# Sums of matrix powers moved from VectorE to TensorE, and next inputs loaded into the preparation's memory

## The chip, the cores and the metric

The kernel runs on one core of a Trainium2 chip. A core has five engines with instruction streams of their own: TensorE (matrix products and transposes, written PE in the profile), VectorE (DVE), ScalarE (ACT), GpSimd (POOL) and SyncE (SP), which here only issues transfers. They meet through semaphores. The metric is the time of the whole kernel on the device in microseconds (us), as the median of several runs.

## The reference

`x` has 16 batches of 512 nodes with 128 features, `adj` is a 512 x 512 row-normalised adjacency matrix. Four layers follow each other, each as `x = layernorm(x + layer(x))`:

```python
# layer 0: two graph convolutions
h = relu(x @ w1_loop + adj @ (x @ w1_neigh) + b1)
h = relu(h @ w2_loop + adj @ (h @ w2_neigh) + b2);  out = (x + h) * 0.5
# layer 1: 8 Euler steps
h = x @ fc_in_w.T + fc_in_b
alph = sigmoid(alpha_train)[:, None];  w_eff = w * clip(d, 0, 1) @ w.T
for _ in range(8):
    h = h + 0.125 * (alph * 0.5 * (adj @ h - h) + h @ w_eff - h + x)
# layer 2: x and its multiples by row sums of adj and of softmax(relu(nv1 @ nv2)), concatenated, @ W + b
# layer 3: attention along 256 edges (gather of the two ends, segment softmax, scatter), @ W_out.T
```

## The kernel before

The 16 batches are worked on in four groups of four. Two streams, `s` = 0 and 1, each have their own buffers and their own four PSUM banks; a group is a turn of a stream, so groups 0 and 1 are turn 0 and groups 2 and 3 are turn 1. Every stage of a group is a function that runs on several engines. The order in which an engine goes through the stages of all groups is written out by hand in `own_order`, one list for each engine: `1.l2.2` there is stage `l2`, part 2, of group 1, and `w.r3` is stage `r3` of the preparation. An engine works its list strictly in order, and waits by semaphore for what each stage needs.

Products with 32-bit accuracy are made of parts: a matrix is split into a high part, mostly copied by ScalarE, and a low part, the difference, made by VectorE or GpSimd; the tile names end in H and L. Scaled copies of the states are made by ScalarE.

The eight Euler steps are not run one by one. A step is linear: with L the part along the nodes and V the part along the features (V is 0.875 I + 0.125 w_eff), eight steps are a sum of binomial terms over powers of V. So a group needs `neigh1`, `conv1`, `pair2`, `neigh2` (layer 0), its statistics (`stats.0`, `norm.0`), `step1`, `step2` (two applications of L), `tz` and `lot` (transposes and products with nine matrices Q) and `giant1`, `giant2` (products with R, the node matrix). Then come `t2` and `l2.0` to `l2.3` (layer 2), `norm.2`, and layer 3: `x3` writes the state to DRAM and gathers its rows by GpSimd's indirect transfers, VectorE adds the two halves (L1310), and `gather`, `qv`, `score`, `spread`, `wout`, `scatter` follow, with VectorE's scans and a reciprocal between `score` and `spread`; then `norm.3` and the store. `awake` is a few products whose result nobody reads.

The preparation (`w.` stages) makes the constant matrices, woven into the first turn. It splits the adjacency matrix into b_hi and b_lo (`adj`, `low`, `lowt`), checks whether b_lo is all zero (`chk`: then the products with it are skipped), makes V (`v`), the row sums (`rowsum`), and L (`lmat`), its second and third states (`r2`, `r3`) and R, the transpose of the last (`rt`). `pw0`, `pw1` and `pw2` make the powers of V, V^2 to V^8, on TensorE, and ScalarE keeps them, times binomials, in VC. `sums` makes SV, the sums of powers, by 28 additions on VectorE over constants that GpSimd made (`sv`, L583). `end` multiplies VC and SV by the input matrix FCN and a centring matrix to get Q (L1380, from `w_q`). Memory of stream 1 and the tiles VC, SV and FJV (together `late`) hold the preparation's data.

The input of group 2 is loaded by SyncE in `norm` of group 0, once its buffer X has been read for the last time (step `y3`), and so for group 3. ScalarE's stage `x0` makes its high part, `triple` multiplies X by 3 for the residual sum, and `t0` does the high part of its transpose.

Lines that the profile names: L613 is GpSimd's low part, L636 its inverse square root, L687 every plain copy of ScalarE, L919 and L1206 or L1209 the normalisation on ScalarE and VectorE, L1191 the statistics, L1380 every product that `products` issues, L1435 the first four products with the adjacency matrix in `r2` and `r3`, L1590 the same in a group's stages, L1461 the transposes of `rt`, L1558 `awake`, L1580 transposes of `t1` and `t2`, L1717 transposes of `gather`, L1299 to L1304 the sums of `l2`, L1328 to L1344 the scans.

## Time and profile before

| what | value |
|---|---|
| median of 3 runs | 685.09 us (684.54 to 687.49) |
| the profiled execution's own time | 684.92 us |
| its span, first to last instruction | 683.1 us |
| TensorE busy | 572.6 us (84%) |
| VectorE busy | 461.0 us (67%) |
| ScalarE busy | 341.0 us (50%) |
| GpSimd busy | 226.6 us (33%) |
| mean granted clock of TensorE | 0.93 |

The profile is of one execution. The time of a run holds the span and some 1.8 us around it. Busy time of an engine is the union of its instructions; a matmul's end is modelled and matmuls overlap. The time of one stage has to be read from the order of time, by engine, where each row says how long the engine was idle before it and which instruction ended that.

### The profile page before, as it was taken

How to read it: one execution, taken by the hardware profiler on the slowest of the kernel's cores; microseconds unless marked ns; L12 is line 12 of the kernel's file. 1: busy time of each engine (PE TensorE's matmuls, PEld its weight loads, DVE VectorE, ACT ScalarE, POOL GpSimd, SP SyncE). 2: the span in 40 equal slices, each digit the busy share in tenths (PEclk: the TensorE clock that was granted, in tenths of full speed). 3: DMA queues.
4: the chain of work that ended last, by engine and by line, in shares of the span. 5: the costliest groups of instructions: out<-in, count | busy, mean ns of one | idle time of the engine just before them, and what ended most of it. 6: DMA issues, size and time to landing. Idle time of an engine off the chain costs nothing.

```text
span 683.1 us, 9229 instructions
## 1 busy us (share of the span) xinstructions
PE 572.6 (84%) x2958; PEld 488.7 (72%) x2958; DVE 461.0 (67%) x1256; ACT 341.0 (50%) x805; POOL 226.6 (33%) x223
## 2 busy tenths in 40 slices
...
DMA packets 28549, 24.60 MB, mean 36 GB/s; under 512 B 3786, under 2 KB 22730, under 8 KB 28500
## 3 DMA queue, kind: packets, MB, share of 16 engines
...
## 4 chain that ended last, share of the span: by engine, by line
PE 61%; DVE 24%; ACT 6%; POOL 4%; issue 3%; DMA 1%; SPq 0%; ACTq 0%; DVEq 0%; POOLq 0%
PE bank L1380 32%; PE bank L1687 12%; DVE stats L1191 6%; PE bank L1604 5%; PE bank L1603 4%; PE bank L1580 2%; PE bank L1590 2%; ACT XF L919 2%; PE bank L1660 2%; POOL small L636 2%; DVE XF L1284 1%; ACT ZH L687 1%; DVE XF L1243 1%; DVE XF L1238 1%; POOL ZL L613 1%
## 5 line engine op out<-in xcount | busy, mean ns | idle before, releaser
L613 POOL TENSOR_TENSOR ZL<-XF,ZH 128x512 fp32r<-128x512 f32 x64 | 82.7, 1326 | 150.8 <-ACT ZH L687 150.8
L636 POOL TENSOR_TENSOR small<-small,minus_half 128x8 f32<-128x8 f32 x32 | 54.9, 1716 | 201.7 <-DVE small L1184 201.7
L919 ACT ACTIVATE XF<-XF,small 128x128 f32<-128x128 f32 x128 | 52.1, 485 | 81.6 <-POOL small L638 54.4
L687 ACT ACTIVATE ZH<-bank 128x128 fp32r<-128x128 f32 (+1 forms) x112 | 35.3, 321 | 97.4 <-PE bank L1380 96.8
L1163 DVE TENSOR_TENSOR ZL<-bank,ZH 128x128 fp32r<-128x128 f32 (+1 forms) x112 | 37.9, 346 | 68.1 <-ACT XF L687 59.2
L1380 PE MATMUL bank<-QH,YR 128*128 128x384 f32 x256 | 75.9, 337 | 0.0
L1604 PE MATMUL bank<-ZL,BTH 128*128 128x512 f32 x192 | 71.3, 402 | 0.0
L1603 PE MATMUL bank<-ZH,BTH 128*128 128x512 f32 x144 | 58.4, 406 | 1.4 <-POOL ZL L613 1.1
L1191 DVE BATCH_NORM_STATS2 stats<-XF 128x6 f32<-128x128 f32 x256 | 55.9, 281 | 2.2
L1687 PE MATMUL bank<-ZH,RH 128*128 128x512 f32 x128 | 51.1, 399 | 2.2 <-POOL ZL L613 1.7
L1687 PE MATMUL bank<-ZH,RL 128*128 128x512 f32 x128 | 50.7, 396 | 0.0
L1687 PE MATMUL bank<-ZL,RH 128*128 128x512 f32 x128 | 50.6, 396 | 0.0
L1380 PEld LDWEIGHTS bank<-QH,YR 128*128 128x128 f32 x256 | 47.3, 188 | 0.0
L1380 PE MATMUL bank<-VH,TH 128*128 128x384 f32 (+1 forms) x128 | 41.0, 320 | 7.2 <-ACT Z L687 6.3
L687 ACT ACTIVATE TH<-bank 128x512 fp32r<-128x512 f32 x48 | 25.5, 602 | 38.5 <-PE bank L1580 26.7
L687 ACT ACTIVATE ZH<-XF 128x512 fp32r<-128x512 f32 x64 | 37.5, 628 | 14.0 <-PE bank L1687 14.0
L1604 PEld LDWEIGHTS bank<-ZL,BTH 128*128 128x128 f32 x192 | 37.2, 194 | 8.9
L1380 PE MATMUL bank<-QL,YR 128*128 128x384 f32 x128 | 43.2, 337 | 0.0
L1380 PE MATMUL bank<-VL,TH 128*128 128x384 f32 (+1 forms) x128 | 40.4, 315 | 0.0
L1380 PE MATMUL bank<-VH,TL 128*128 128x384 f32 (+1 forms) x128 | 40.2, 314 | 0.0
L687 ACT ACTIVATE Y<-bank 128x256 f32<-128x256 f32 (+1 forms) x97 | 35.1, 419 | 9.6 <-PE bank L1380 6.3
L1603 PEld LDWEIGHTS bank<-ZH,BTH 128*128 128x128 f32 x144 | 27.8, 193 | 9.8 <-issue 2.3
...
## 6 DMA issues: line engine op xcount, KB each, us to landing
...
Z<-x_rows,ends_at POOLq DMA_INDIRECT x16, 3.6
...
```

The costliest lines, as they stand in the source:

```text
L613: g.tensor_tensor(lo, whole, raw(hi), ALU.subtract).then_inc(pool_done[s], 1)
L636: g.tensor_tensor(sm[:, 6, :], sm[:, 5, :], minus_half[:, :], ALU.pow).then_inc(pool_done[s], 1)
L687: return A.activation(out_, in_, ACT.Copy, **more)
L919: A.activation(to[s][:, a, b, :], src[s][:, a, b, :], ACT.Identity, bias=sm[:, 0, at_c:at_c + 1], scale=sm[:, 6, at_c:at_c + 1]).then_inc( ...
L1163: ins = (v.tensor_tensor(lo, part, raw(hi), ALU.subtract) if shift is None else v.scalar_tensor_tensor(lo, part, shift, raw(hi), ALU.add, ...
L1191: v.bn_stats(stats[s][:, a * GB + b, :], src[s][:, a, b, :]).then_inc(dve_done[s], 1)
L1380: last = T.matmul(out_, lhs_t, rhs, start=n == 0, stop=n == len(terms) - 1)
L1580: last = T.transpose(bank[s][b][:, block_of(a)], X[s][:, a, b, :], ident[:, :])
L1590: T.matmul(bank[s][a][:, :], *operands(a, 0, BTH, ZH), start=True, stop=False)
L1603: T.matmul(bank[s][a][:, :], *operands(a, m, BTH, ZH), start=False, stop=False)
L1604: last = T.matmul(bank[s][a][:, :], *operands(a, m, BTH, ZL), start=False, stop=m == NB - 1)
L1687: last = T.matmul(bank[s][a][:, :], lhs_t, rhs, start=m == 0 and i == 0, stop=m == NB - 1 and i == 2)
```

## The change

It has four parts.

The sums. V is written as I - U. GpSimd makes U and U times 0.125 (`u`), and the products of `pw1` get a third, U U. The sums SV are then made by TensorE, two at a time, in four stages `s0` to `s3` of five, five, five and three products of 128 x 128, each from the pair before and from VC; ScalarE copies each pair from PSUM. `s0` stands behind `0.pair2`, `s1` to `s3` around `r3` and `rt`, which move from ahead of `0.pair2` to behind `0.neigh2`. VectorE's 28 additions and GpSimd's eight constants go.

The scalings. b_lo's scaling by 1/r and the scaling of the adjacency matrix by c (with a new column `c_pos`) are done by ScalarE, four copies of 128 x 512 each. The mean for FCN is taken by ScalarE in a copy, FCN is made by GpSimd, and CENTRE, 0.875 I and 0.125 I are made by GpSimd at the start. `low_sum` now follows all of b_lo.

The next input. Groups 2 and 3 are loaded into `x_next`, which is the memory of `late`, in a stage `load` of their own: for group 2 once the preparation has left that memory, for group 3 once group 2's `triple` has read it. `x0` and `triple` read from there; `triple` now also waits for `y3` of the group before.

The lists. All six orders are redrawn. Besides the stages above: `w.pw0` ahead of `0.neigh1` on TensorE; `0.conv1` ahead of `w.pw1`; `0.t2` and `0.l2.0`, `0.l2.1` ahead of `1.lot.0`; `2.t0` behind `1.l2.3` on ScalarE; `1.x3` and `1.gather` ahead of `2.norm.0` on VectorE; all of `2.l2` ahead of `3.lot.1`; `2.gather` ahead of `3.giant2`, `2.qv` ahead of `3.t2` and `2.score` behind `3.l2.3`.

```diff
-        power = scratch("F1", [EULER_STEPS - 1, D])
+        power = scratch("F1", [EULER_STEPS, D])
+        U, U_DT = scratch("F1", [D]), scratch("F1", [D])
+        V2, V34_UU, UU, V58 = power[:, 0:1, :], power[:, 1:4, :], power[:, 3, :], power[:, 4:8, :]
+        x_next = scratch("late", [NB * GB, D]).rearrange("p (a b) d -> p a b d", a=NB)
...
+        sum_bank = [w_bank[1]] + [bank[0][bank_of("step1", i)] for i in range(1, 4)]
...  (tensor, before and after, cut to what moves)
-  w.adj w.low w.chk w.v 0.neigh1 w.pw0 w.r2 w.pw1 0.conv1 w.pw2 w.r3 w.rt 0.pair2 0.neigh2 1.neigh1 0.step1 1.awake.7 0.t1 1.conv1 0.step2
+  w.adj w.low w.chk w.v w.pw0 0.neigh1 w.r2 0.conv1 w.pw1 w.pw2 0.pair2 w.s0 0.neigh2 w.s1 w.r3 w.s2 w.rt w.s3 1.neigh1 0.step1 0.t1 1.awake.7 1.conv1 0.step2
-  1.tz.0 0.t2 1.tz.1 1.lot.0 1.tz.2 0.l2.0 0.l2.1 0.l2.2 0.l2.3 1.lot.1
+  1.tz.0 0.t2 1.tz.1 0.l2.0 0.l2.1 1.lot.0 1.tz.2 0.l2.2 0.l2.3 1.lot.1
-  2.neigh2 1.gather 2.awake.5 1.qv 1.score 2.step1
+  2.neigh2 1.gather 1.qv 1.score 2.awake.5 2.step1
-  3.lot.0 3.tz.2 2.t2 3.lot.1 3.tz.3 3.lot.2 3.lot.3 2.l2.0 2.l2.1 2.l2.2 3.giant1 2.l2.3 3.giant2 3.t2 3.l2.0 3.l2.1 3.l2.2 3.l2.3 2.gather 2.qv 2.score 2.spread
+  3.lot.0 2.t2 3.tz.2 2.l2.0 2.l2.1 2.l2.2 2.l2.3 3.lot.1 3.tz.3 3.lot.2 3.lot.3 3.giant1 2.gather 3.giant2 2.qv 3.t2 3.l2.0 3.l2.1 3.l2.2 3.l2.3 2.score 2.spread
...  (scalar, the same way)
-  0.t0 0.neigh1 w.pw0 w.r2 w.pw1 0.conv1 0.triple w.pw2 w.rt 0.pair2 1.x0 0.norm.0 1.t0 0.split1
+  0.t0 w.pw0 0.neigh1 w.r2 0.conv1 0.triple 0.pair2 w.pw1 w.pw2 w.s0 w.s1 w.s2 w.rt w.s3 1.x0 0.norm.0 0.split1 1.t0
-  1.l2.0 1.l2.1 0.norm.3 2.x0 2.t0 1.l2.2 1.l2.3 2.neigh1
+  1.l2.0 1.l2.1 0.norm.3 2.x0 1.l2.2 1.l2.3 2.t0 2.neigh1
-  1.norm.2 2.norm.0 2.split1 1.gather 1.qv 1.score
+  1.norm.2 2.norm.0 1.gather 1.qv 2.split1 1.score
...  (vector, the same way)
-  0.neigh1 w.r2 w.pw1 w.pw2 w.r3 0.pair2 w.rt 0.neigh2 0.norm.0 w.sums 1.t0
+  0.neigh1 w.r2 w.pw1 w.pw2 0.pair2 0.neigh2 w.r3 w.rt 0.norm.0 1.t0
-  1.l2.0 1.l2.1 0.norm.3 2.t0 1.l2.2 2.neigh1 1.l2.3 2.pair2 1.norm.2 2.neigh2 2.norm.0 1.x3 1.gather 1.qv
+  1.l2.0 1.l2.1 1.l2.2 0.norm.3 2.t0 2.neigh1 1.l2.3 2.pair2 1.norm.2 2.neigh2 1.x3 1.gather 2.norm.0 1.qv
...  (gpsimd and sync, the same way)
-  2.stats.1 3.split3 2.stats.2 3.stats.1 2.x3
+  2.stats.1 2.stats.2 2.x3 3.split3 3.stats.1
-  0.x3 0.qv 0.norm.3 1.x3
+  0.x3 2.load 0.qv 0.norm.3 3.load 1.x3
...
+            def next_x(turn, s):
+                if s == 0:
+                    sync.wait_ge(w_dve_done, after(w_dve_steps, 0, "log_in"))
+                    sync.wait_ge(w_pool_done, after(w_pool_steps, 0, "one_hot"))
+                else:
+                    sync.wait_ge(act_done[0], after(act_steps, turn, "x_3", NB - 1))
+                load(s, turn * STREAMS + s)
...  (scalar)
             def w_low():
                 for a in range(NB):
-                    ac.wait_ge(w_dve_done, after(w_dve_steps, 0, "b_lo", a))
+                    ac.wait_ge(w_dve_done, after(w_dve_steps, 0, "rest", a))
+                    copy(b_lo[:, a, :], b_lo[:, a, :], scale=r_inv[:, a:a + 1]).then_inc(w_act_done, 1)
...
             def w_lmat():
+                ac.wait_ge(w_dve_done, after(w_dve_steps, 0, "w_by_d"))
+                ac.wait_ge(w_act_done, after(w_act_steps, 0, "b_lo_t", NB - 1))
+                for a in range(NB):
+                    copy(l_whole[:, a, :], adj_sb[:, a, :], scale=c_pos[:, a:a + 1]).then_inc(w_act_done, 1)
...  (vector)
-            def w_sums():
-                nonlocal n
-                dv.wait_ge(w_pool_done, after(w_pool_steps, 0, "sv", EULER_STEPS - 1))
-                dv.wait_ge(w_dve_done, after(w_dve_steps, 0, "v8"))
-                for p in range(1, EULER_STEPS):
-                    if p > 1:
-                        dv.wait_ge(dve_chain, n)
-                    v_p = V if p == 1 else power[:, p - 2, :]
-                    for k in range(EULER_STEPS - p):
-                        v.scalar_tensor_tensor(SV[:, k, :], v_p, DT * comb(k + p, k), SV[:, k, :],
-                                               ALU.mult, ALU.add).then_inc(dve_chain, 1)
...  (tensor)
+            def w_sums(i):
+                k = EULER_STEPS - 1 - 2 * i
+                dt_ident = SV[:, EULER_STEPS - 1, :]
+                if i == 0:
+                    pt.wait_ge(w_dve_done, after(w_dve_steps, 0, "v8"))
+                    pt.wait_ge(w_act_done, after(w_act_steps, 0, "c2", 1))
+                else:
+                    done, steps, what, j = reader("step1", i)
+                    pt.wait_ge(done[0], after(steps, 0, what, j))
+                    pt.wait_ge(w_act_done, max(after(w_act_steps, 0, f"s{i - 1}", 0),
+                                               after(w_act_steps, 0, *(("c4", 1) if i == 1 else ("c8", 2 * i - 3)))))
+                first, second = sum_bank[i][:, D:2 * D], sum_bank[i][:, 0:D]
+                if i == 3:
+                    last = products(second, [(U, SV[:, 1, :]), (dt_ident, VC[:, 1, :]), (ident[:, :], ident[:, :])])
+                else:
+                    products(first, [(U, SV[:, k, :]), (dt_ident, VC[:, k, :])])
+                    last = products(second, [(UU, SV[:, k, :]), (U_DT, VC[:, k, :]), (dt_ident, VC[:, k - 1, :])])
+                last.then_inc(w_pe_done, 1)
```

## Rows read from the trace of the kernel before

**Rows 1.** The page, busy time of the engines, us and share of the span.
```profile
PE 572.6 (84%) x2958; PEld 488.7 (72%) x2958; DVE 461.0 (67%) x1256; ACT 341.0 (50%) x805; POOL 226.6 (33%) x223
```

**Rows 2.** TensorE's waits: what waited for whom, us in total, times, longest.
```profile
PE bank L1380 <- DVE XF L1344: 14.8, 2, 8.8
...
PE bank L1380 <- DVE TL L1163: 6.9, 4, 5.7
PE bank L1380 <- ACT Z L687: 6.3, 1, 6.3
```

**Rows 3.** TensorE in order of time, 28 to 115: start, us, operation, idle before.
```profile
30.49 1.20 PE L1435 MATMUL bank<-ZH,BTH 128*128 128x512 f32 x4 [0.45 <-DVE XF L1087]
...
45.22 0.38 PE L1380 MATMUL bank<-FJV,XF 128*128 128x128 f32 x2
45.44 0.81 PE L1380 MATMUL bank<-XF 128*128 128x384 f32 x2
47.03 1.20 PE L1435 MATMUL bank<-ZH,BTH 128*128 128x512 f32 x4 [0.78 <-DVE XF L1096]
...
54.61 1.91 PE L1461 MATMUL bank<-ident,L__56 128*128 128x128 f32 x16
...
63.27 1.17 PE L1590 MATMUL bank<-ZH,BTH 128*128 128x512 f32 x4 [1.09 <-DVE ZL L1163]
...
85.67 2.05 PE L1590 MATMUL bank<-ZH,BTH 128*128 128x512 f32 x4 [7.23 <-POOL ZL L613]
...
94.96 1.77 PE L1558 MATMUL bank<-BTH 128*128 128x512 f32 x7
...
105.22 1.10 PE L1590 MATMUL bank<-ZH,BTH 128*128 128x512 f32 x4
```

**Rows 4.** TensorE in order of time, 364 to 390.
```profile
376.38 3.32 PE L1717 MATMUL bank<-ident,Z 128*128 128x128 f32 x16 [11.43 <-DVE Z L1310]
...
387.95 1.20 PE L1590 MATMUL bank<-ZH,BTH 128*128 128x512 f32 x4
```

**Rows 5.** TensorE in order of time, 580 to 684.
```profile
589.95 3.67 PE L1580 MATMUL bank<-ident,XF 128*128 128x128 f32 x16 [8.96 <-ACT XF L919]
...
637.69 2.38 PE L1717 MATMUL bank<-ident,Z 128*128 128x128 f32 x16
```

**Rows 6.** One stretch: length, busy PE, PEld, DVE, ACT, POOL, granted clock, DMA.
```profile
82.30:89.10 6.80, 3.43 (x8) 2.79 (x9) 6.70 (x14) 5.75 (x11) 4.98 (x4) 0.50 0.00 0
```

**Rows 7.** ScalarE: a group of 0 to 50 (busy, mean ns), then order of time.
```profile
L723 ACT ACTIVATE L__56<-Z,cols 128x512 f32<-128x512 f32 x4 | 2.9, 712 | 0.0
...
322.99 2.18 ACT L687 ACTIVATE ZH<-XF 128x512 fp32r<-128x512 f32 x4
...
620.98 1.49 ACT L687 ACTIVATE Y<-bank 128x256 f32<-128x256 f32 x5 [0.90 <-PE bank L1380]
```

**Rows 8.** VectorE: a group of 80 to 93, then order of time.
```profile
L1109 DVE SCALAR_TENSOR_TENSOR SV<-XF,SV 128x128 f32<-128x128 f32 x21 | 9.0, 485 | 0.2
...
343.95 1.78 DVE L1300 SCALAR_TENSOR_TENSOR Y<-Y,cols 128x512 f32<-128x512 f32 x1
374.94 1.29 DVE L1310 TENSOR_TENSOR Z<-Z 128x512 f32<-128x512 f32 x2
598.68 0.75 DVE L1300 SCALAR_TENSOR_TENSOR Z<-Z,cols 128x512 f32<-128x512 f32 x1
617.04 2.13 DVE L1209 TENSOR_SCALAR XF<-XF,small 128x128 f32<-128x128 f32 x8
624.42 0.68 DVE L1328 TENSOR_TENSOR_SCAN XF<-edge,bank 16x256 f32<-16x256 f32 x1 [2.60 <-PE bank L1380]
```

**Rows 9.** GpSimd's indirect gathers in order of time; the page's us to landing.
```profile
368.29 0.94 POOL L662 DMA_INDIRECT Z<-x_rows,ends_at  x1 [0.30 <-issue]
...
626.19 0.95 POOL L662 DMA_INDIRECT Z<-x_rows,ends_at  x1 [0.30 <-issue]
...
Z<-x_rows,ends_at POOLq DMA_INDIRECT x16, 3.6
```

More of the change, by code:

```diff
@@ L1 @@
 from contextlib import ExitStack
+from functools import partial
 from math import comb
```

238 lines of the change are left out of this document (129 added, 109 removed).

## The prediction

> **What bounds the kernel.** Read the page first. TensorE is busy for 572.6 us, 84% of the span; VectorE has 461.0, ScalarE 341.0 [rows 1]. So most of the span is TensorE's own work, which this change does not shorten, and the time lies in the stretches in which TensorE stands still. The view of TensorE's waits names them [rows 2], and its order of time says where they are: 7.23 us ahead of the first `0.step1` [rows 3], 6.3 us inside `1.l2.2` [rows 2], 11.43 us ahead of `1.gather` [rows 4], 8.96 us ahead of `3.t2` [rows 5], 5.7 us ahead of `2.qv`, and 14.8 us in two stretches while VectorE computes the scores' scans [rows 2]. Idle time costs twice: in 82.3 to 89.1 the granted clock is 0.50, that is 1.2 of 2.4 GHz, just after the 7.23 us of idleness, and the first four products of `0.step1` take 2.05 us where those of `0.neigh2`, at full clock, take 1.17 [rows 3, 6].
>
> **Preparation, the head.** Two sets of four 128x512 scalings by a column leave VectorE. On ScalarE one takes 0.71 us [rows 7], and in a row of them the next starts some 0.1 before the last ends, so ScalarE gets about 8 x 0.61 = 4.9 us and the mean's copy, some 0.3. VectorE is not what the head waits for afterwards; ScalarE is: its chain is the four transposed copies (to 11.6), `b_lo` 2.4, `low_sum` 3.0, BTL 2.0, the copies of `w.v`, `x0` 2.2, `row_sum` 3.0, `l_off` 2.4, then eight at 0.58 for `l_hi` and the scaled copy. That ends near 31.6, and VectorE's last low part near 32.3, where `w.r2` began at 30.49 [rows 3]. TensorE meets the same time by itself, as `w.pw0` now stands ahead of `0.neigh1` and holds it until V is there (some 22.7 for 20.3). Cost: +2.
>
> **Preparation, the body.** `w.r3` and `w.rt` leave the place ahead of `0.pair2` for the place behind `0.neigh2`. From the start of `w.r3` to the end of `w.rt` is 47.03 to 56.5, 9.5 us [rows 3]. `0.pair2` can't take all of it: ScalarE finishes `w.r2` near 45 and the hidden layer near 49.7, POOL's low parts of it (1.25 each) near 51.2, and ScalarE's `0.triple` (2.2) stands ahead of its copies, so VectorE walks the eight pieces at 0.7 each from 52 to 57.7. `0.neigh2` starts near 57.9, not 63.27: 5.4 earlier. Behind it TensorE does `neigh2` 7.6, `s1`, `r3` 7.6, `s2`, `rt` 1.9, `s3`, `1.neigh1` 7.6. The eighteen products of the sums are new: one of 128 columns follows the next within 0.22 us [rows 3], so 4.0 us, 2.9 of them behind `neigh2`. `1.neigh1` also waits: VectorE's four low parts of R (2.5) end near 80, and ScalarE can only begin `1.x0` behind `w.s3`, near 79, with POOL 1.3 behind. So `1.neigh1` runs 80.3 to 87.9 and `0.step1` starts near 88.3, 2.6 later than the 85.67 of before, at full clock.
>
> What VectorE loses comes back here. Its 28 additions took 10.7 us from 80.82, 9.0 of them for 21 at 0.485 [rows 8], ahead of `1.t0`, `1.neigh1` and `0.step1`'s sums; on TensorE they were covered by `0.step1` at half clock and the seven idle products of `awake` (94.96 to 96.7). After the change `0.step1` ends near 95.9, 0.9 later than the 94.96 at which `awake` began, `0.t1` follows at once, `awake` and `1.conv1` follow it, and `0.step2` starts near 105.3, where it was 105.22 [rows 3]. I take the preparation as **0**. Its bounds: +3.5 if `1.neigh1` waits as computed and nothing of the 10.7 helps; -5 if TensorE is never idle between 48 and 105 (7.2 of idleness and 1.7 for the clock, less 4.0 of products).
>
> **Turn 0 and its end.** `0.t2` and `0.l2` move ahead of `1.lot.0`. TensorE has no idleness worth naming there; I count **0**, one either way. The next input is now loaded ahead of `0.qv`. By itself it gains nothing: ScalarE's `2.x0` starts at 322.99 with no idle time in its row, right behind `0.norm.3` [rows 7], so the transfer from `in_x` was not what it waited for. What gains is that `2.t0` no longer stands ahead of `1.l2.2`, whose banks TensorE waits for 6.3 us [rows 2]: its four copies are those of `2.x0` in size, 2.18 us [rows 7], less 0.1 of overlap; with 0.4 for the half clock that followed the wait, **-2.5**. If the wait is not reached in time, VectorE's `2.t0` and `0.norm.3` are late next, with 3 us to spare before `2.neigh1`.
>
> VectorE now sums the gathered rows ahead of `2.norm.0`. The last gather is issued at 368.29 and lands some 3.6 later, near 372 [rows 9]; the sums ran at 374.94 [rows 8] and TensorE started at 376.38 [rows 4]. It can now start at 373.3. But ScalarE's order still has `2.norm.0` (to 375.6) ahead of the copies of `1.gather`, so `1.qv` starts near 376.8 for 381.5, ScalarE gives its eight copies ahead of `2.split1`, and the scores wait for VectorE's `2.norm.0`. `1.score` ends near 385.7, `awake` adds 1.2, `2.step1` starts near 386.9 for 387.95 [rows 4]: **-1.1**.
>
> A cost in this stretch shows in rows: VectorE's products with two inputs in SBUF take 1.78 us at 343.95, while POOL works, and 0.75 at 598.68, while it doesn't [rows 8]. `1.l2.2` now meets the last microsecond of POOL's `2.x0`. The Trainium skill's page SBUF — State Buffer, section Who interferes with whom, says that a VectorE instruction with two SBUF inputs contends with a GpSimd instruction that reads SBUF; by that rule, with which the two rows agree, all four sums double, some 3 us more. The sum above stands without it, since VectorE has those 3 us.
>
> **The end.** `2.l2.3` moves ahead of `3.giant1` and `2.gather` takes its place ahead of `3.giant2`. Sixteen transposes cost 1.75 us at full clock, more than the 0.9 of idleness that went with `l2.3`; with POOL's first low part 0.4 late, `3.giant2` ends **+1.3** later. From its end (580.99) `3.t2` still waits for `3.norm.1`, 8.96 us [rows 5]. `2.qv` (2.9) now lies in that wait, but its copies on ScalarE, eight in some 2.9 us (five in 1.49 [rows 7]), stand ahead of `3.t2`'s; TensorE's slow transposes hide half of it, so `3.l2` starts 1.6 and ends 1.2 later. Then `2.gather`, the 5.7 us of waiting behind it [rows 2] and `2.qv` are gone and `2.score` follows at once. VectorE, however, has `3.norm.2` ahead of the scans: it ends at 619.17 [rows 8], and 1.2 later is 620.4, where the scans began at 624.42 [rows 8]. 4.0 earlier; `2.spread` and `2.wout` follow as before, and `3.gather` starts 3.9 earlier than 637.69 [rows 5]. The gathered rows allow it: last issue at 626.19, landed 3.6 later, +1.2, sums 1.3: 632.3. Behind `3.gather` the order of all engines is as it was (45.4 us to the end). Net **-2.6**; bounds -5 (the gathered rows set the time) and +1 (the scans gain nothing).
>
> **Sum.** 0 + 0 - 2.5 - 1.1 - 2.6 = -6.2 on the profiled execution's 684.92 us: 678.7. It stands 0.17 below the median of the runs shown, so no correction. What a measurement of this kernel tells from no change is about 0.5%, 681.7 to 688.5.
>
> **Rivals.** (a) Preparation pays. TensorE hardly idles there and its clock stays at the upper level; ScalarE's chain has more air than I gave it. For it: only 7.23 us of TensorE's idleness has to be filled and 9.5 us of work is brought there [rows 3]. Then -5: 673.7. The Trainium skill's page TensorE: Matmul & The Clock Gate, section HAM oscillation — how this bites in real kernels, warns against idle stretches of TensorE because the clock falls after them; by that rule, which the 0.50 stretch bears out, this closing pays beyond its idleness. (b) The end doesn't pay: ScalarE's copies of `2.qv` delay `3.t2` in full and the scans stay behind `3.norm.2`; net +1 instead of -2.6: 682. (c) The preload does not do what it says and the reordering at the turn's end brings nothing either, as another wait takes over in `1.l2.2` (VectorE's sums, doubled by POOL): 3.6 less, 682. (d) Slower: the moved `r3` and `rt` are not covered. One mechanism: `1.x0` waits on ScalarE behind `w.s3`, so 9.5 + 4.0 us on TensorE lie in the path between `0.neigh2` and `0.step1` while `0.norm.0` is held behind `w.rt`. 13.5 less the 5.4 that `neigh2` gained is 8.1, the head's 2 on top, and nothing won behind: 678.7 + 10 = 689. It decides from where `0.step2` starts later than 115 (105.2, +6.2 and the 3.4 of the margin).
>
> **Chances.** My forecast 0.45, own range 675 to 681; (a) 0.25; (b) 0.13; (c) 0.10; (d) 0.07. The range takes in (a) to (c) and their bounds: 671 to 684. Faster by over 0.5%: 0.45 + 0.25 + a third of (b) and (c) = 0.77; within: 0.17; slower: 0.06.
>
> **What would show it.** `w.r2` starting near 32; `0.neigh2` near 58; `0.step1` near 88 without a low clock; `0.step2` near 105; no wait over 4.5 us in `1.l2`; `1.gather` waiting some 8 us; `2.qv` between `3.giant2` and `3.t2`; the scans 37 to 40 us behind `3.giant2`, and 45 us from `3.gather` to the end. Wrong if `0.step2` moves by over 4 us, or `3.gather` keeps its distance to `3.giant2`.

## The result and the profile after

The changed kernel takes **683.28 us** (median of 10 runs, 681.33 to 684.49); the kernel before, beside it, 686.25 (684.54 to 687.49). The ratio is 0.9961, 95% interval 0.995 to 0.9973: 3.0 us or 0.4% less, inside the 0.5% that the prediction called no change. The forecast was 678.7, 6.2 less. The profiled execution took 684.49, span 682.2; it is the slowest of the ten. A second profile of the same kernel has a span of 680.5.

The page of the changed kernel, busy time of the engines [rows 1]:
```profile
PE 582.2 (85%) x2996; PEld 494.2 (72%) x2996; DVE 449.2 (66%) x1214; ACT 344.8 (51%) x819; POOL 224.9 (33%) x223
```
VectorE has 11.8 us less, TensorE 9.6 more, the 18 products of the sums among it. TensorE's waits in the changed kernel (us in total, times, longest) [rows 2]:
```profile
PE bank L1400 <- DVE XF L1364: 21.9, 2, 13.1
...
PE bank L1765 <- DVE Z L1330: 7.8, 1, 7.8
PE bank L1628 <- ACT XF L966: 6.1, 1, 6.1
PE bank L1400 <- ACT Z L716: 4.7, 2, 4.3
```
The 6.3 of `1.l2.2` is 4.3, the 11.43 ahead of `1.gather` 7.8, the 8.96 ahead of `3.t2` 6.1, the 5.7 ahead of `2.qv` is gone, and 7 us more are waited for the scans (21.9 for 14.8). So the waits moved as forecast, and only half of the time came.

TensorE in order of time in the preparation, changed kernel (start, us, operation, idle before) [rows 3]:
```profile
34.10 1.20 PE L1455 MATMUL bank<-ZH,BTH 128*128 128x512 f32 x4 [1.29 <-DVE XF L1123]
...
58.80 1.17 PE L1638 MATMUL bank<-ZH,BTH 128*128 128x512 f32 x4 [0.19 <-DVE ZL L1183]
...
81.04 1.68 PE L1638 MATMUL bank<-BTH,ZH 128*128 128x512 f32 x4 [2.43 <-ACT ZH L716]
...
90.26 1.10 PE L1638 MATMUL bank<-ZH,BTH 128*128 128x512 f32 x4
...
106.70 1.09 PE L1638 MATMUL bank<-ZH,BTH 128*128 128x512 f32 x4
```
`w.r2` starts at 34.10 (forecast 32), `0.neigh2` at 58.80 (58), `1.neigh1` at 81.04 (80.3), `0.step1` at 90.26 (88), `0.step2` at 106.70 (105.3). About 1 us of each is the execution's: the adjacency landed at 6.8 for 5.8, and in the profile of the kernel before with other lists it landed at 6.9 as well. New is the wait of 2.43 us ahead of `1.neigh1` and the clock behind it.

TensorE at the turn's end, changed kernel [rows 4]:
```profile
373.76 3.64 PE L1765 MATMUL bank<-ident,Z 128*128 128x128 f32 x16 [7.76 <-DVE Z L1330]
378.25 0.55 PE L1400 MATMUL bank<-TH,gH 128*128 128x256 f32 x1 [0.84 <-DVE TL L1183]
...
383.97 1.89 PE L1400 MATMUL bank<-Y,a_pad 128*16 128x256 f32 x8 [1.02 <-ACT Y L716]
...
386.31 1.43 PE L1604 MATMUL bank<-BTH 128*128 128x512 f32 x5
387.58 1.10 PE L1638 MATMUL bank<-ZH,BTH 128*128 128x512 f32 x4
...
390.61 0.47 PE L1651 MATMUL bank<-ZH,BTH 128*128 128x512 f32 x1 [0.53 <-POOL ZL L642]
```
`1.gather` starts at 373.76 for 376.38, though the turn was entered 1.3 late (`0.wout` at 303.98 for 302.67): 3.9 us are won. `1.score` keeps 2.9 of them, `2.step1`, at 387.58 for 387.95, 1.7, and `2.lot.0` 0.7. Almost all of the 3.9 comes from the earlier sums of the gathered rows. The 2.1 us that the wait of `1.l2.2` got shorter are gone before that. VectorE's first product of `2.neigh1` and TensorE's first of `2.pair2`, kernel before and then changed kernel:
```profile
337.81 0.68 DVE L1221 TENSOR_TENSOR Y<-bank,r_row 128x512 f32<-128x512 f32 x1
...
348.72 0.36 PE L1380 MATMUL bank<-w2H,TH 128*128 128x256 f32 x1 [0.78 <-ACT Y L821]
```
```profile
339.61 1.88 DVE L1241 TENSOR_TENSOR Y<-bank,r_row 128x512 f32<-128x512 f32 x3
...
350.51 0.36 PE L1400 MATMUL bank<-w2H,TH 128*128 128x256 f32 x1 [1.76 <-POOL TL L642]
```
Counted from the start of `0.wout`, VectorE gets to `2.neigh1` at 35.14 before, at 35.63 in this profile and at 35.14 in the second one. From 4 us behind `0.wout` to there VectorE's rows show no idle time over 0.2 us in any of the three. GpSimd's eight low parts hang on it by way of ScalarE's copies. They end at 48.9 before, at 48.9 and 48.5 after, and TensorE waits for them. `2.neigh2` starts at 54.58 before, 54.34 and 54.15 after: 0.2 to 0.4 us of the 2.1 are left.

TensorE in the last part, changed kernel [rows 5]:
```profile
571.02 1.91 PE L1765 MATMUL bank<-ident,Z 128*128 128x128 f32 x16
...
573.35 0.47 PE L1735 MATMUL bank<-ZH,RH 128*128 128x512 f32 x1 [0.41 <-POOL ZL L642]
...
593.75 3.48 PE L1628 MATMUL bank<-ident,XF 128*128 128x128 f32 x16 [6.13 <-ACT XF L966]
...
612.60 1.90 PE L1400 MATMUL bank<-Y,a_pad 128*16 128x256 f32 x8
...
628.18 3.78 PE L1400 MATMUL bank<-XF,head_of 16*128 16x256 f32 x8 [13.15 <-DVE XF L1364]
631.88 3.78 PE L1400 MATMUL bank<-w_out,Y 128*128 128x128 f32 x16
635.46 3.08 PE L1765 MATMUL bank<-ident,Z 128*128 128x128 f32 x16
```
And VectorE's scans there [rows 8], which begin when `3.norm.2` ends and not when `2.score` does (615.03):
```profile
621.17 1.11 DVE L1229 TENSOR_SCALAR XF<-XF,small 128x128 f32<-128x128 f32 x4 [0.76 <-POOL small L665]
622.20 0.67 DVE L1348 TENSOR_TENSOR_SCAN XF<-edge,bank 16x256 f32<-16x256 f32 x1
```

**Stretches.** Since each execution has its own chance delays, the runs below are read by stretches of TensorE, each from one profile. Each number is the difference of two starts in the order of time: TensorE's first instruction (7.61 before); the transposes of `0.tz` (117.75 before); `0.wout` (302.67); `2.lot.0` (417.25); `3.lot.0` (513.54); `3.giant2` (569.63); `2.spread` (630.41); `3.scatter` (666.87); the end.
```
                          prep   turn 0  turn's  groups  3.lot.0  to 2.   to 3.    to the
                                         end     2, 3    giant2   spread  scatter  end
before                   110.14  184.92  114.58   96.29   56.09   60.78   36.45   16.26
changed                  110.63  184.76  113.90   97.82   57.65   54.83   36.67   17.35
changed, again           110.44  184.21  115.25   97.75   57.64   54.85   35.73   16.26
e1  tail as before       112.43  184.73  115.41   97.95   55.70   60.63   35.35   16.27
e2  turn as before       112.57  185.21  114.44   97.97   57.75   54.85   36.08   16.27
e3  groups as before     110.83  185.02  113.81   96.41   57.86   56.04   36.70   17.35
e4  prep, preload only   110.59  185.09  114.79   96.40   55.94   60.76   36.45   16.26
e5  before, new orders   110.47  185.04  114.61   97.87   57.44   56.30   35.44   16.26
e6  load as before       110.55  184.76  116.44   97.90   57.66   54.83   35.47   16.27
e7  awake at 1.gather    110.48  184.55  115.52   97.86   57.75   54.83   35.69   16.27
e8  awake in the tail    110.41  184.18  115.30   97.91   57.64   62.88   32.48   16.26
e9  no awake, 2.step1    110.82  184.98  113.89   97.86   57.98   54.87   36.61   17.26
e10 awake in the scans   112.59  184.87  115.47   97.88   57.65   54.84   32.87   16.27
e11 awake in all         112.50  184.72  114.32   97.86   57.66   56.40   31.67   16.26
e12 split1 first         110.43  184.29  117.36   97.95   57.76   56.13   36.72   17.35
e13 awake at 1.neigh1    110.40  184.61  115.41   97.90   57.99   54.86   35.40   16.27
e14 best                 110.55  184.93  113.66   96.31   57.88   56.34   33.60   17.36
e15 best and turn        110.59  184.65  113.73   96.30   57.86   56.13   34.39   16.26
e16 before, new tail     110.17  184.69  114.71   96.29   57.45   54.87   36.61   17.23
e17 and awake            110.15  184.42  115.19   96.42   57.57   56.80   32.75   16.27
```

### The profile page after: what moved, and what is told of

It is laid out like the page before. It is cut to its first block, busy times and chain, and to the rows that moved or that the text cites. A ratio compares the mean times of both kernels' runs of the same rounds, so it can differ in the third digit from the quotient of the medians.

```text
span 682.2 us, 9288 instructions
## 1 busy us (share of the span) xinstructions
PE 582.2 (85%) x2996; PEld 494.2 (72%) x2996; DVE 449.2 (66%) x1214; ACT 344.8 (51%) x819; POOL 224.9 (33%) x223
## 4 chain that ended last, share of the span: by engine, by line
PE 56%; DVE 27%; ACT 8%; POOL 4%; issue 3%; DMA 1%; SPq 0%; ACTq 0%; DVEq 0%; POOLq 0%
PE bank L1400 26%; PE bank L1735 12%; DVE stats L1211 7%; PE bank L1652 5%; PE bank L1651 4%; POOL ZL L642 3%; PE bank L1628 2%; ACT ZH L716 2%; PE bank L1638 2%; DVE XF L1304 1%; PE bank L1708 1%; DVE XF L1324 1%; DVE XF L1380 1%; DVE XF L1263 1%; DVE XF L1258 1%
## 5 line engine op out<-in xcount | busy, mean ns | idle before, releaser
L642 POOL TENSOR_TENSOR ZL<-XF,ZH 128x512 fp32r<-128x512 f32 x56 | 71.6, 1311 | 90.2 <-ACT ZH L716 90.2
L716 ACT ACTIVATE ZH<-XF 128x512 fp32r<-128x512 f32 x56 | 33.4, 636 | 15.1 <-PE bank L1735 13.9
```

Source lines behind the costliest of these rows:

```text
L642: g.tensor_tensor(lo, whole, raw(hi), ALU.subtract).then_inc(pool_done[s], 1)
L716: return A.activation(out_, in_, ACT.Copy, **more)
```

## The experiments

Medians are of 6 to 12 runs, taken beside runs of the kernel before (its medians 685.2 to 686.5); the interval of a ratio, about 0.0015 to 0.002 either way, is 1 to 1.4 us, so the stretches say where and the medians how much.

**e1, the last part as before.** All lists from `3.tz.1` on:
```
-3.lot.0 2.t2 3.tz.2 2.l2.0 .. 2.l2.3 3.lot.1 .. 3.giant1 2.gather 3.giant2 2.qv 3.t2 3.l2.0 .. 3.l2.3 2.score
+3.lot.0 3.tz.2 2.t2 3.lot.1 .. 2.l2.2 3.giant1 2.l2.3 3.giant2 3.t2 3.l2.0 .. 3.l2.3 2.gather 2.qv 2.score
```


> The changed kernel with the last part of its lists (from 3.tz.1 to the end, and POOL's from 2.stats.1) in the order of the kernel before; all else is the changed kernel. By the two traces this part entered 2.15 us late (TensorE's 3.tz at 513.47 for 511.31) and left 0.9 us early, so the order won about 3.0: this kernel takes 683.3 + 3.0 = 686.3 (ratio to the kernel before 1.000). By the term of the prediction it won 2.6: 685.9. Rival (b) of the prediction: the order of the end wins nothing, what was won came from elsewhere: 683 or less.

687.49, ratio 1.0012 (0.9998 to 1.0027). The order is worth 3.5 us, with some 1.3 either way; rival (b) falls. The stretches: `3.giant2` 1.9 earlier, `2.spread` 5.8 later than with the new order.

**e2, the turn's end as before.**
```
ScalarE  -2.x0 1.l2.2 1.l2.3 2.t0 .. 2.norm.0 1.gather 1.qv 2.split1
         +2.x0 2.t0 1.l2.2 1.l2.3 .. 2.norm.0 2.split1 1.gather 1.qv
VectorE  -1.l2.2 0.norm.3 2.t0 2.neigh1 1.l2.3 .. 1.x3 1.gather 2.norm.0
         +0.norm.3 2.t0 1.l2.2 2.neigh1 1.l2.3 .. 2.norm.0 1.x3 1.gather
TensorE  -1.gather 1.qv 1.score 2.awake.5     +1.gather 2.awake.5 1.qv 1.score
```


> The changed kernel with the turn's end (ScalarE from 0.norm.3, VectorE from 1.l2.1, to 1.score, and TensorE's awake ahead of 1.qv) in the order of the kernel before, the preload kept. By the prediction this part was worth 2.5 + 1.1 = 3.6: this kernel then takes 686.9. By the two traces it was worth 0.7 only (1.3 late at 1.t2, 0.64 late behind 2.step2), because the 2.6 us won at 1.gather were lost again ahead of 2.step1: 684.0. Rival: the order wins nothing at all: 683.3.

685.51, ratio 0.9989 (0.9971 to 1.0007): 1.9 us above the changed kernel by the ratios, with an interval of 0.4 to 3.4. Its preparation fell on the value 112.57 in the profile. Its stretch of the turn's end is 114.44. Over all profiles the old order has 114.4 to 115.2 (five, mean 114.7). The new one, with the preload and without further edits there, has 113.7 to 113.9 in three and 115.25 to 115.5 in five (mean 114.8), and 114.6 without the preload (e5): by these it wins nothing. Median and stretches don't agree here; the forecast 3.6 lies just outside the one and far outside the other.

**e3, groups 2 and 3 as before.**
```
-2.lot.0 2.tz.2 3.neigh1 2.lot.1 3.conv1 2.tz.3 2.lot.2 3.pair2 3.neigh2 2.lot.3 2.giant1
+2.lot.0 2.tz.2 3.neigh1 3.conv1 2.lot.1 3.pair2 2.tz.3 2.lot.2 3.neigh2 2.lot.3 2.giant1
```


> The changed kernel with the interleaving of groups 2 and 3 (3.neigh1 to 2.giant1: 3.conv1 and 3.pair2 against 2.lot.1 and 2.tz.3, VectorE's 2.tz.2 and 2.tz.3) in the order of the kernel before. Theory from the two traces: the new order costs 1.5 us (2.tz 0.64 late, 2.giant1 2.15 late, a new wait of 1.16 us at 457.4 ahead of 3.neigh2 for VectorE), and nothing behind takes it back: this kernel takes 681.8. Rival, the prediction, which counted this order at nothing: 683.3. Second rival: the delay is absorbed in the 6.1 us wait ahead of 3.t2: also 683.3, with 2.giant1 earlier and 3.t2 where it was.

683.85, ratio 0.9967 (0.9951 to 0.9982). The stretch is 96.41 for 97.82, the 1.5 expected. The changed kernel (first row) and this one (second), TensorE at the first products of `3.neigh2`:
```profile
458.56 1.16 PE L1638 MATMUL bank<-ZH,BTH 128*128 128x512 f32 x4 [1.16 <-DVE ZL L1183]
```
```profile
457.87 1.08 PE L1642 MATMUL bank<-ZH,BTH 128*128 128x512 f32 x4
```
The new order puts `3.pair2` straight ahead of `3.neigh2`, so TensorE stands still for VectorE's low parts; the old one had `2.tz.3` and `2.lot.2` between them. But `3.t2` and `3.l2`, 0.5 earlier, then lay in a longer stretch at the low clock. Of these three rows (length, busy PE, PEld, DVE, ACT, POOL, granted clock) the first is this kernel's, the others the changed kernel's:
```profile
590.80:601.10 10.30, 7.26 (x29) 6.83 (x30) 5.46 (x14) 7.13 (x20) 1.37 (x2) 0.50 0.00 0
```
```profile
590.10:596.90 6.80, 3.15 (x15) 3.10 (x16) 4.14 (x17) 4.49 (x15) 1.87 (x2) 0.50 0.00 0
596.90:601.10 4.20, 3.37 (x21) 2.74 (x20) 2.48 (x4) 3.40 (x9) 0.00 (x0) 1.00 0.00 0
```
1.2 of the 1.5 went there in this execution, and the median shows no gain. The second rival (absorbed in the wait ahead of `3.t2`) is wrong in its place, since that wait stayed 6.13, and near the truth in its sum.

**e4, the preparation and the preload alone.** All four reordered parts behind the preparation as before.
```
-TensorE, ScalarE, VectorE, POOL: the new order from 1.tz.0 on
+the order of the kernel before
```


> The changed preparation and the preload alone: all four reordered parts behind the preparation (0.t2/0.l2, the turn's end, groups 2 and 3, the last part) in the order of the kernel before. By the prediction the preparation and the preload are worth 0: 686.2. By the trace, TensorE's w.end lies 1.5 late, 0.97 of it from the landing of the adjacency that differs from run to run: 686.8. Rival (a) of the prediction, the preparation pays 5 us: 681.3. Rival: the preload costs, as 1 MB more is moved while POOL, the spills or the gathers want the memory: over 688.

687.02, ratio 1.0012 (0.9997 to 1.0028): +0.8. Rival (a), 5 us less, falls: this is 5 to 7 us away from it.

**e5, the kernel before with the new orders.** The complement.
```
-the kernel before's lists from 1.tz.0 on
+the changed kernel's (without 2.load and 3.load)
```


> The kernel before, its preparation and its loads untouched, with the four reordered parts of the changed kernel (0.t2/0.l2, the turn's end, groups 2 and 3, the last part): the complement of the run with the preparation and the preload alone. If the parts add up, this is 683.3 - 0.8 = 682.5 (ratio 0.995): the new orders win 3.7 and the preparation costs 0.8. By the terms of the prediction the orders win 6.2 and the preparation nothing: 680.0 (0.991). Rival: the orders need the preload (the load behind 0.norm.3 then lands too late for 2.x0 ahead of 1.l2.2): 686 or more, with 2.x0 waiting for x. In its profile, TensorE's first transposes at 7.6 as before, and the last adjacency block landing at 5.8, would say that the 1 us of the changed preparation's start is its own; 6.8 and 8.6 that it is the execution's.

683.4, ratio 0.9963 (0.9949 to 0.9978): 2.5 us, the whole change's gain within the interval. Its first transposes start at 8.73 and the adjacency lands at 6.93, so that microsecond is not the new preparation's. `2.x0` did not wait for its input.

**e6, the load as before.**
```
-return X[s][:, a, :, :] if turn == 0 else x_next[:, a, :, :]
+return X[s][:, a, :, :]
+        if turn < TURNS - 1:   # in norm.3, behind y3
+            load(s, turn * STREAMS + (STREAMS + s))
```


> The changed kernel, but the next groups' input is loaded behind the last normalisation into X, as before, and not ahead into the preparation's memory. The prediction gave the preload 0 of itself: 683.3 (0.996), with the input landing about a microsecond ahead of 2.x0. Rival (the preload is what pays): 2.x0 waits for the input and 1.l2.2 for its copies, 686 (1.000). Second rival, the preload costs, because it moves 1 MB while the spills and gathers of x run: 682 or less (0.994).

685.6, ratio 0.9995 (0.998 to 1.0011): 2.3 us above the changed kernel, 1.0 to 3.6. The prediction's 0 is at least doubtful. The profile shows a way: the last block landed at 325.82, ScalarE's `2.x0` waited 0.62 for it, `1.l2.2` waited 5.00 for 4.26 and the turn's end took 116.44. In e5, with the same load, it landed at 324.30, 0.33 ahead of `2.x0`, and cost nothing; in the kernel before at 322.31, 0.68 ahead. So the late load has a margin of under a microsecond that not every execution keeps, and the preload looks like an insurance rather than a gain of its own. The longer wait is 0.7 of the 2.3; the rest stays open.

**e7, idle products ahead of `1.gather`.**
```
-2.neigh2 1.gather 1.qv
+2.neigh2 1.awake.28 1.gather 1.qv
```


> The changed kernel with 28 idle products of 512 columns on TensorE in the 7.8 us of waiting ahead of 1.gather. Theory: the turn's end gave back what it won because TensorE's clock is low there (368.2 to 381.8, 1.gather and 1.qv take 3.65 and 4.69 us at 0.5 for 2.0 and 3.1 at full clock): then 1.qv ends some 2.5 us earlier and 2.step1 starts 2 earlier: 681.3 (0.993). Rival: 2.step1 waits for POOL's low parts of 2.split1, behind ScalarE's eight copies; these end when 1.qv ends, so of 2.5 at most 1.6 arrives: 682. Second rival: it wins nothing (683.3), as the scores' copies or the gathers set the time.

682.82, ratio 0.9952 (0.9931 to 0.9973): nothing that can be told from the changed kernel. `1.qv` did run at full clock, but the low stretch came later, 383.7 to 390.5, over the scores and the products of `awake` behind them, and `2.step1` started 5.9 behind `1.score`.

**e8, idle products in the last part, first try.**
```
-2.qv 3.t2 .. 2.score 2.spread .. 3.score 3.spread
+2.qv 3.awake.22 3.t2 .. 2.score 2.awake.44 2.spread .. 3.score 3.awake.26 3.spread
```


> The changed kernel with idle products on TensorE in the three long waits of the last part: 22 ahead of 3.t2 (6.1 us), 44 ahead of 2.spread (13.2 us), 26 ahead of 3.spread (8.8 us). Theory: TensorE's clock, low in 617.4 to 637.8 and 651.5 to 668.6, is what makes 2.spread, 2.wout and 3.gather take 10.1 us and 3.spread to 3.scatter 12; at full clock 2.spread and 2.wout take 3.8 for 7.3. What hangs on the chain is about 3 us behind 2.spread, 3 behind 3.spread, 1 at 3.t2: 677 (0.987). Rival: ScalarE and VectorE pace these stretches by their copies, and only 1 to 2 us arrive: 681.5 (0.9935). Second rival: the products themselves delay the work they stand ahead of, by up to 0.4 us each: 684.

688.52, ratio 1.0039 (1.0025 to 1.0054): 5.3 slower. TensorE, this kernel:
```profile
624.87 12.19 PE L1609 MATMUL bank<-BTH 128*128 128x512 f32 x44 [8.97 <-DVE XF L1359]
636.99 1.99 PE L1405 MATMUL bank<-XF,head_of 16*128 16x256 f32 x8
638.91 2.05 PE L1405 MATMUL bank<-w_out,Y 128*128 128x128 f32 x16
640.80 1.93 PE L1770 MATMUL bank<-ident,Z 128*128 128x128 f32 x16
```
The idle products write into the bank of the scores, so they waited for a scan to read it (8.97), and then ran past the scans' end. None of the three accounts fits: not the clock's gain, not 0.4 for a product. But the rows behind them price the clock: spread 1.99 for 3.78, `2.wout` 2.05 for 3.78. The 22 ahead of `3.t2` closed the wait and won nothing: `3.l2` started 4.3 behind `3.t2` as in the changed kernel, with a wait of 2.01 for VectorE's low parts.

**The changed kernel again.**
```
(no edit)
```


> The changed kernel once more, in the same call as the next three, to measure them against it on the same chip and to get a second profile of it. Expected: 683.3 (ratio 0.996). If TensorE's time between 1.score and 2.step1 is 3.6 us as in its first profile, the five runs with the same order and about 6 us were the exception; if it is about 6, the first profile was. The adjacency in the first profile landed at 6.8 for 5.8: if it does so here too, that and not the new preparation is its late start.

683.14, ratio 0.9956 (0.994 to 0.9972). Its turn's end is the other kind:
```profile
382.26 2.96 PE L1404 MATMUL bank<-Y,a_pad 128*16 128x256 f32 x8 [2.12 <-DVE Y L1343]
...
386.12 2.50 PE L1608 MATMUL bank<-BTH 128*128 128x512 f32 x5
388.42 1.70 PE L1642 MATMUL bank<-ZH,BTH 128*128 128x512 f32 x4
```
```profile
382.90:389.70 6.80, 6.80 (x17) 3.53 (x15) 2.89 (x5) 3.68 (x7) 4.31 (x4) 0.50 0.23 73
```
`1.score` starts 0.7 earlier in the turn than in the first profile, and `2.step1`, behind eight products of the scores at 2.96 for 1.89 and five idle ones at 2.50 for 1.43, is 1.85 later. Both kinds come from one program: the low stretch lies over `1.gather` and `1.qv`, or over the scores and `awake`.

**e9, no idle products ahead of `2.step1`.**
```
-1.score 2.awake.5 2.step1
+1.score 2.step1
```


> The changed kernel without the five idle products that now stand between 1.score and 2.step1. Theory: in five of seven profiles with the new order the clock is at 0.5 from 1.score on (383 to 390), the five products take 2.5 us there, on the path, and 2.step1 starts 6.1 us behind 1.score for 3.6: without them it starts 1.4 to 2.5 earlier: 681.5 (0.9933). Rival: POOL's low parts of 2.split1, begun at 382 to 384 at 1.25 us each, hold 2.step1 anyway, and nothing arrives: 683.3.

683.66, ratio 0.9962 (0.9948 to 0.9977): nothing. `2.step1` starts 1.1 earlier and then waits 0.91 and 0.53 for POOL's low parts; `2.lot.0` comes out at the same 113.89. The rival holds, at least for this kind of execution.

**e10, idle products in the scans, without that wait.**
```
-2.score 2.spread .. 3.score 3.spread
+2.score 3.awake.48 2.spread .. 3.score 3.idle.30 3.spread
+def idle(turn, s, n):
+    pt.wait_ge(dve_done[0], after(dve_steps, TURNS - 1, "y3", NB - 1))
+    for _ in range(n):
+        T.matmul(bank[0][0][:, :], BTH[:, 0, 0:P], BTH[:, 0, :], start=True, stop=True)
```


> The changed kernel with idle products in the two scans' waits of the last part, this time with no wait of their own on the scores (which cost the earlier run of this kind 9 us of idleness, and then 44 products past the scan's end) and of a size that ends before the scan does: 48 (11.3 us of 13.2) and 30 (7.1 of 8.8). Theory: the low clock behind the scans costs 1.8 us in each spread and about 1.6 in each wout by the earlier run's rows (1.92 for 3.70 and 3.27 for 4.88), 0.7 in 3.gather: 7.5 us together: 676 (0.985). Rival: ScalarE's and VectorE's copies behind each product pace these stretches; then 2 to 3 us: 681 (0.992).

681.36, ratio 0.9923 (0.9905 to 0.9942): 2.3 less than the changed kernel beside it, 0.6 to 3.9. The rival's size, not the theory's 7.5: from `2.spread` to `3.scatter` the profile has 32.87 for 35.7. TensorE does its products sooner and waits for the copies instead.

**e11, all of these.**
```
+1.awake.28 ahead of 1.gather; 3.awake.48, 3.idle.30 as in e10
-2.awake.5
```


> The two edits together, and 28 idle products ahead of 1.gather as in the earlier run: if each is worth what its theory says, 683.3 - 1.8 - 7.3 - 1 = 673 (0.981). By the rivals 681. A candidate for the fastest version.

681.52, ratio 0.9935 (0.9918 to 0.9952): no more than e10.

**e12, `2.split1` first.**
```
ScalarE  -1.gather 1.qv 2.split1      +2.split1 1.gather 1.qv
VectorE  -1.x3 1.gather 2.norm.0      +1.x3 2.norm.0 1.gather
```


> The changed kernel with 2.split1 ahead of 1.gather on ScalarE again, and 2.norm.0 between 1.x3 and 1.gather on VectorE (it has 3.8 us of idleness there). What it tells apart: from 1.wout's and 0.wout's products on, the stretch to 2.lot.0 takes 114.6 with the old order, and with the new one 113.9 in three profiles and 115.3 to 115.5 in five. Theory: ScalarE's work behind 2.norm.0 (2.split1 4.6, the gathered copies 2.0, 1.qv's copies 3.6) is the path to 2.step1, whichever stands first, so the 3.9 us that TensorE wins at 1.gather can't arrive: this kernel's stretch is 114 to 115 too, and its time 683 to 684. Rival: POOL's low parts, 5 us behind ScalarE, hold 2.step1 in the new order alone; with 2.split1 first both gains stand, the stretch is 112 and the time 681.

686.98, ratio 1.0025 (1.0006 to 1.0044): 4 us slower, the turn's end 117.36. Both accounts fall. GpSimd's low parts of `2.split1` in the changed kernel, and then in this one:
```profile
385.05 5.41 POOL L642 TENSOR_TENSOR ZL<-XF,ZH 128x512 fp32r<-128x512 f32 x4 [9.90 <-ACT ZH L716]
```
```profile
376.43 4.94 POOL L646 TENSOR_TENSOR ZL<-XF,ZH 128x512 fp32r<-128x512 f32 x4 [2.29 <-ACT ZH L720]
```
and TensorE in this kernel:
```profile
372.70 3.60 PE L1769 MATMUL bank<-ident,Z 128*128 128x128 f32 x16 [7.76 <-DVE Z L1334]
381.78 0.55 PE L1404 MATMUL bank<-TH,gH 128*128 128x256 f32 x1 [5.48 <-DVE TL L1187]
...
387.93 1.89 PE L1404 MATMUL bank<-Y,a_pad 128*16 128x256 f32 x8 [1.02 <-ACT Y L720]
```
`1.qv` starts as far into the turn as in e2 (78.4 and 78.7 behind `0.wout`), but its products begin at the low clock (0.55 for 0.35) and `1.score` follows 6.15 behind instead of 4.11; then come 1.4 of `awake`. The old order had these idle products in the wait ahead of `1.qv`. So the order on ScalarE matters, and where the idle products stand decides what it costs.

**e13, idle products ahead of `1.neigh1`.**
```
-w.s3 1.neigh1
+w.s3 0.awake.9 1.neigh1
```


> The changed kernel with nine idle products in the 2.4 us of waiting that the new preparation has ahead of 1.neigh1. Theory: the new preparation takes 110.5 us to 0.tz in seven of eleven profiles and 112.5 in four, by whether the clock's low stretch behind that wait lasts 3.4 or 6.8 us: filled, it takes 109.5 to 110.3 always, and the median falls by 1 to 1.5: 682.0 (0.9935). Rival: the clock doesn't fall for that wait, or falls later instead, and nothing changes: 683.2.

682.46, ratio 0.9953 (0.9935 to 0.9971): not to be told from the changed kernel. The profiles speak for the theory: without them the low stretch there is 6.8 us long and the preparation takes 112.4 to 112.6 in four of 13, else 110.4 to 110.8; with them 110.4, 110.55 and 110.6 in three of three (e13 to e15), with no low clock there. Three are too few to call it shown, and the 109.5 to 110.3 of the theory were not reached. e1's stretch and e13's:
```profile
81.40:88.20 6.80, 6.71 (x15) 4.42 (x15) 5.49 (x6) 5.57 (x12) 5.66 (x5) 0.50 0.00 0
```
```profile
80.50:84.00 3.50, 2.65 (x9) 1.45 (x9) 3.50 (x3) 3.50 (x10) 3.50 (x3) 1.00 0.00 0
```

**e14 and e15, together.**
```
e14: groups 2 and 3 as in e3; 0.awake.9 as in e13; 3.awake.48, 3.idle.30 as in e10
e15: also 1.awake.28 ahead of 1.gather, no 2.awake.5
```


> The changed kernel with the order of groups 2 and 3 as before (1.5 us to 3.lot.0 by all profiles of both kinds), nine idle products ahead of 1.neigh1, 48 ahead of 2.spread and 30 ahead of 3.spread: if all add up, 683.2 - 1.5 - 1 - 2 = 678.7 (0.988). Rival, from the run with that order alone (683.9): its 1.5 us are taken back behind 3.l2, where the clock's low stretch then lasts longer (590.8 to 601.1 for 590.1 to 596.9): 680.5.

> The same with 28 idle products ahead of 1.gather and none between 1.score and 2.step1: the stretch from 0.wout to 2.lot.0 is 114.3 with them (one profile) for 113.9 or 115.4: another 0.5: 678.2. Rival: nothing, 678.7.

681.93, ratio 0.9942 (0.9919 to 0.9964), and 679.87, ratio 0.9913 (0.9895 to 0.9931). e15 is 0.87% faster than the kernel before and its interval lies below the changed kernel's.

**e16 and e17, the last part alone on the kernel before.**
```
e16: the kernel before's lists, from 3.tz.1 (POOL: 2.stats.1) on those of the changed kernel
e17: also 3.awake.48 ahead of 2.spread, 3.idle.30 ahead of 3.spread
```


> The kernel before with only the last part of the lists changed (from 3.tz.1 on, and POOL's from 2.stats.1). By the stretches of the profiles so far the last part wins 4.1 (1.7 lost to 3.giant2, 5.9 or 4.6 won to 2.spread), and the rest of the change costs what is missing to 3.0 (0.3 or 2.3 in the preparation, 1.5 between groups 2 and 3, nothing at the turn's end): this kernel takes 686.2 - 4.1 = 682.1 (0.994), faster than the whole change by 1. Rival: the parts help one another (the last part wins only behind the new turn's end or with the new order of groups 2 and 3): 684 to 686 (0.997 to 1).

> The same with 48 idle products ahead of 2.spread and 30 ahead of 3.spread. In the changed kernel they won 1.8 us by the medians and 2.9 to 4 by the profiles (the stretch from 2.spread to 3.scatter 32.9 and 31.7 for 35.7): here 682.1 - 2.5 = 679.6 (0.990), as much as the best version of the changed kernel. Rival: the awake products win only what the low clock's place in that execution allows, and on the average under 1: 681.3.

683.01, ratio 0.9961 (0.9947 to 0.9974), and 680.13, ratio 0.9908 (0.9889 to 0.9927). The order of the last part alone gives the ratio of the whole change; the kernel before with it and with 78 idle products is as fast as the best version of the changed one. Between 610 and 670 the clock is low over 615.6 to 636.1 and 649.8 to 666.8 in e16's profile, over 629.8 to 636.6 alone in e17's. The idle products don't keep it up altogether: it fell behind the wait of 2.06 us that was left after them. TensorE in e17:
```profile
616.18 11.17 PE L1563 MATMUL bank<-BTH 128*128 128x512 f32 x48
...
629.40 3.43 PE L1385 MATMUL bank<-XF,head_of 16*128 16x256 f32 x8 [2.06 <-DVE XF L1349]
```

## Why the prediction was wrong, step by step

- **Preparation, 0: nearly right; `1.neigh1` mis-sized.** e4 measures +0.8 (-0.2 to +1.9). The starts came as worked out (80.3 and 81.04 for `1.neigh1`, with the 1 us of the late adjacency), and `0.step1` ran at full clock, as forecast. What was missed: `1.neigh1` was to take 7.6 us and took 9.2 (81.04 to 90.26). In the second profile it took as long at full clock throughout (80.64 to 89.80) and stood still for GpSimd's low parts, twice for 0.54. The clock behind the new wait of 2.43 us comes on top: of the 13 profiles of the new preparation without idle products it is low there for 3.4 us in five, for 6.8 in four and not at all in four. With the 6.8 the stretch takes 2.3 more than before, else 0.3. The bound -5 fell with rival (a): the 7.23 of idleness was closed, and the work brought there, the new wait and the longer `1.neigh1` took its place. The page TensorE: Matmul & The Clock Gate of the Trainium skill (section HAM oscillation — how this bites in real kernels) warns against idle stretches of TensorE, as the clock falls behind them; nine of these 13 profiles agree, four do not.
- **Turn 0, 0: right**, 184.2 to 185.2 in all profiles.
- **The preload, 0: not settled.** e6 against the changed kernel says 2.3 (1.0 to 3.6), e5 says that the orders win as much without it.
- **The turn's end, -2.5: this step failed.** The wait of `1.l2.2` fell by 2.1 us, near the 2.5, but the forecast took it as won for good, with 3 us to spare for VectorE ahead of `2.neigh1`. VectorE had nothing to spare. Before the change it came to `2.neigh1` at 337.81, without idle time on the way and 1.1 us after TensorE's product was done (336.74), and in the changed kernel it comes there as far into the turn as before or later. 0.2 to 0.4 us are left at `2.neigh2`. This is read from rows; no run made VectorE's part shorter to test it.
- **The turn's end, -1.1: this step failed too.** `1.gather` started 3.9 us earlier in the turn, where both terms together promised 5.6 (2.5, and 373.3 for 376.38). The forecast took the eight copies of `1.qv` on ScalarE ahead of `2.split1` as free. `2.split1`'s first copy moved from 375.46 to 384.31, and GpSimd's low parts, four at 1.3, end at 390.5 for 381.2: in executions like the first profile they hold `2.step1` (0.53 of waiting in the changed kernel, 1.4 in e9, where the idle products are gone and nothing is won). In the others, the scores and `awake`, now on the path, run at the low clock. `2.step1` starts 1.7 us earlier in the turn in the first profile and 0.2 later in the second, for the 3.6 earlier of both terms. Over the profiles the stretch is what it was, 114.8 for 114.7. The median of e2 leaves room for 0.4 to 3.4 us of gain; that difference stays open.
- **The doubled sums.** The four sums of `1.l2.2` take 0.74 or 0.75 each from 331.48, as GpSimd's low parts of `2.x0` end at 331.27. The rule of the Trainium skill, page SBUF — State Buffer, section Who interferes with whom, was given for an overlap that did not come. Where VectorE and GpSimd do overlap, the trace agrees with it: the last operation of `1.l2.1`, at 325.97, takes 1.64 us while GpSimd works from 325.70 on, and so it did before the change (324.18).
- **Groups 2 and 3: a step that the prediction did not have.** Their new order was in the diff and was not costed. It costs 1.5 us to `3.lot.0` in every profile (97.8 to 98.0 for 96.3 to 96.4 in all). The median of e3 does not show it.
- **The end, -2.6: right in kind, mis-sized.** `3.giant2` is 1.8 late for 1.3; `2.gather`'s 1.91 replaced no idleness. `3.t2` waits 6.13 as worked out (8.96 less `2.qv`'s 2.9). The scans start behind `3.norm.2` and not behind `2.score`, 37.4 us behind the end of `3.giant2` (584.79), in the forecast's 37 to 40. In the kernel before they started 43.4 behind it, so 6.0 us are won there for the 4.0 of the forecast: `2.qv`'s copies were to delay `3.norm.2` by 1.2, and it ended 0.7 earlier (37.5 for 38.2), in e3 and e5 0.5 to 0.8 later. From `3.giant2` to `2.spread` the stretches have 54.8 or 54.9 in eight profiles and 56.0 to 56.3 in three, for 60.7: 5.5 won, where 3.9 were forecast. Less the 1.8 that is 3.7 for 2.6. e1 measures 3.5, e16 2.7 (1.8 to 3.6).
- **The sum.** By the stretches' means: +0.9 or, without the four long ones, +0.3; 0; 0; +1.5; +1.8 - 5.5; 0 = -1.3 to -1.9. The medians say -3.0, -3.4 to -1.9 by the interval. About a microsecond is not accounted for: part of what groups 2 and 3 lose seems to be taken back behind (e3), and a stretch of one execution is no mean. What is shown: the last part alone gives -2.7, the rest together about nothing. The medians of single parts don't add up either: with one part as before, the kernel loses 3.5 (e1), 1.9 (e2), 0.4 (e3) and 2.3 (e6), 8 together, where the whole wins 3.0. Each is uncertain by some 1.3 to 1.5 us either way, and the parts may lean on one another; no run tells which.

None of the rivals is what happened: (a) and (b) fell by e4 and e1, (d) did not come. (c) had the turn's end bring nothing, which is what the stretches say, but not its reason: the wait of `1.l2.2` stayed short and VectorE's sums there were not doubled. The waits that took over were those for GpSimd, in `2.pair2` 23 us behind `1.l2.2` and in `2.step1` 60 us behind it.
